# A three-layer gated graph network: order of border items changed, weight sums of layers two and three split in halves

## What was changed

Three things are moved; no arithmetic is added.

- In the border items GpSimd makes `ta_lo` T4 ahead of the low part of the state (`state_lo`); ScalarE computes the gate `r_gate(a_ps, 0, 0)` ahead of the high part of the state (`state_hi`); VectorE makes `corner_sum` ahead of the first candidate gate.
- In the first item VectorE makes the two shared sums ahead of the low parts of the last raw weights, and GpSimd makes `ln_lo(0, 1)` behind `ta_low(0, 0, T4)`.
- In the first pair the four weight sums of layers two and three are made in two halves, two sums in the odd item before and two in the item that first uses them, each with its own ScalarE copy (`forms_high`).

```diff
 # GpSimd
             def forms_low(l, k):
-                pool.wait_ge(form_hi_ready, FORMS + l)
+                pool.wait_ge(form_hi_ready, FORMS + 2 * (l - 1) + k // 2 + 1)
...
                 ta_low(0, 0, T3)
-                ln_lo(0, 1)
                 formh_low(3)
                 form_low(3)
                 ta_low(0, 0, T4)
+                ln_lo(0, 1)
                 sum_h0(0, 1, True)
...
-                state_lo(*before(p, q))
-                ta_low(p, q, T4)
+                if q in (0, ITEMS - 1):
+                    ta_low(p, q, T4)
+                    state_lo(*before(p, q))
+                else:
+                    state_lo(*before(p, q))
+                    ta_low(p, q, T4)
 # ScalarE
                 if forms:
-                    act.wait_ge(form_ready, FORMS * (forms + 1))
-                    act.activation(wx_hi[:, forms, 3:3 + FORMS, :, :], form_sb[:, :, :, :],
-                                   ACT.Copy).then_inc(form_hi_ready, 1)
+                    forms_high(forms, 0)
...
                 copy_m1n(p, q)
+                if first and q in (2, 4):
+                    forms_high(l, 2)
                 copy_m5(p, q)
...
-                state_hi(*ended, first)
-                act.wait_ge(rz11_ready, items(p, q))
-                r_gate(a_ps, 0, 0)
+                if q in (0, ITEMS - 1):
+                    act.wait_ge(h_new, items(*ended))
+                    act.wait_ge(rz11_ready, items(p, q))
+                    r_gate(a_ps, 0, 0)
+                    state_hi(*ended, first)
+                else:
+                    state_hi(*ended, first)
+                    act.wait_ge(rz11_ready, items(p, q))
+                    r_gate(a_ps, 0, 0)
...
+            def forms_high(l, k):
+                act.wait_ge(form_ready, FORMS * l + k + 2)
+                act.activation(wx_hi[:, l, 3 + k:5 + k, :, :], form_sb[:, k:k + 2, :, :],
+                               ACT.Copy).then_inc(form_hi_ready, 1)
 # VectorE
                 make_form(0, 3)
+                shared_sum(0, 0)
+                shared_sum_n(0, 0)
                 rawh_low_last()
                 raw_low_last(0)
-                shared_sum(0, 0)
-                shared_sum_n(0, 0)
...
+                if first and q in (2, 4):
+                    make_form(l, 2)
+                    make_form(l, 3)
                 dve.wait_ge(ta_lo_ready[T1], items(*ended))
...
+                if q in (0, ITEMS - 1):
+                    corner_sum(p, q)
                 dve.wait_ge(n11_ready, items(p, q))
                 gate_n(p, q, 0, 0, an_ps)
                 pre_n(p, q, 0, 0, an_ps)
...
-                corner_sum(p, q)
+                if q not in (0, ITEMS - 1):
+                    corner_sum(p, q)
                 corner_sum_n(p, q)
                 if first and q % 2 == 1 and l + 1 < LAYERS:
                     dve.wait_ge(form_lo_ready, form_count(l, FORMS))
-                    for k in range(FORMS):
-                        make_form(l + 1, k)
+                    make_form(l + 1, 0)
+                    make_form(l + 1, 1)
```

## The program it belongs to

```python
h = jnp.maximum(_layernorm(x, axis=-1), 0.0)
A = (adj != 0).astype(x.dtype)
for i in range(3):
    m = jnp.einsum('bnd,de->bne', h, weight[i])
    aggr = jnp.einsum('bst,bsd->btd', A, m)
    gi = aggr @ w_ih.T + b_ih
    gh = h @ w_hh.T + b_hh
    i_r, i_z, i_n = jnp.split(gi, 3, axis=-1)
    h_r, h_z, h_n = jnp.split(gh, 3, axis=-1)
    r = jax.nn.sigmoid(i_r + h_r)
    z = jax.nn.sigmoid(i_z + h_z)
    n = jnp.tanh(i_n + r * h_n)
    h = (1.0 - z) * n + z * h
out = x + h
```

## Baseline

| | before |
|---|---|
| median of 3 runs | 1778.93 us (1778.88 to 1782.56) |
| profiled execution | 1782.46 us, span 1780.6 us |
| granted TensorE clock, mean | 0.995 |
| busy: TensorE (PE) | 1696.5 us, 95% |
| busy: VectorE (DVE) | 1547.0 us, 87% |
| busy: ScalarE (ACT) | 1274.6 us, 72% |
| busy: GpSimd (POOL) | 1030.7 us, 58% |

### Its profile

The page is one execution under the profiler, slowest core; times in us unless marked ns, Lnnn a source line. Parts: engine busy times, 40 slices in busy tenths (PEclk is TensorE's granted clock), DMA queues, the critical chain, the costliest instruction groups (busy, mean ns, idle before and its releaser), DMA issues.

```text
span 1780.6 us, 37307 instructions
## 1 busy us (share of the span) xinstructions
PE 1696.5 (95%) x13739; PEld 1338.2 (75%) x13739; DVE 1547.0 (87%) x2801; ACT 1274.6 (72%) x2502; POOL 1030.7 (58%) x820
## 2 busy tenths in 40 slices
PE   7899999999999999999999999999999999999997
PEld 4677777777777787777777778777777877777775
DVE  7888988889898898988889898898988989888877
ACT  6677676867777777676767767677677776868674
POOL 5547466565655657566465655646556475654642
PEclk9999999999999999999999999999999999999998
DMA  5234333433243434333433333433333342433231
GB/s 156 76 73 106 73 83 92 99 91 88 62 115 76 104 81 99 74 86 89 101 89 95 60 97 94 95 84 75 103 82 97 84 107 70 86 89 75 45 78 48
DMA packets 337870, 154.80 MB, mean 87 GB/s; under 512 B 270672, under 2 KB 321104, under 8 KB 337744
## 3 DMA queue, kind: packets, MB, share of 16 engines
q1 hardware_dynamic: 337744, 152.88, 35.7%
HBM read 69.47 MB, written 16.78 MB: 48 GB/s over the span
## 4 chain that ended last, share of the span: by engine, by line
PE 31%; DVE 29%; issue 16%; POOL 14%; ACT 8%; DMA 2%; DVEq 0%; SPq 0%; ACTq 0%; POOLq 0%
PE agg_ps L1362 5%; PE agg_ps L1364 5%; POOL hT_lo L476 4%; POOL ta_lo L482 4%; DVE r_sb L985 4%; DVE r_sb L977 3%; DVE n_sb L964 3%; PE b_ps L1315 2%; POOL nat_lo L518 2%; DVE ta_sb L930 2%; DVE n_sb L970 2%; PE b_ps L1318 2%; PE b_ps L1317 2%; DVE pn_ps L1023 2%; ACT r_sb L627 2%
## 5 line engine op out<-in xcount | busy, mean ns | idle before, releaser
L482 POOL TENSOR_TENSOR ta_lo<-ta_sb,ta_hi 128x256 f16<-128x256 f32 x384 | 311.1, 812 | 158.1 <-ACT ta_hi L613 157.4
L476 POOL TENSOR_TENSOR hT_lo<-hT,hT_hi 128x1024 f16<-128x1024 f32 x95 | 202.2, 2128 | 296.3 <-ACT hT_hi L608 296.3
L1362 PE MATMUL agg_ps<-mask,nat_hi 128*128 128x512 f16 x768 | 291.3, 379 | 5.4 <-DMA nat_lo<-hT_lo 5.4
L1364 PE MATMUL agg_ps<-mask,nat_lo 128*128 128x512 f16 x768 | 291.4, 379 | 0.0
L488 POOL TENSOR_TENSOR th_lo<-th_sb,th_hi 128x512 f16<-128x512 f32 x96 | 118.3, 1233 | 260.2 <-ACT th_hi L618 260.2
L608 ACT ACTIVATE hT_hi<-hT 128x1024 f16<-128x1024 f32 x95 | 100.4, 1057 | 169.9 <-DVE hT L995 169.6
L1315 PE MATMUL b_ps<-th_hi,wh_hi 128*128 128x256 f16 x576 | 157.7, 274 | 51.7 <-POOL ta_lo L482 42.3
L627 ACT ACTIVATE r_sb<-stage,bsum,gate_unscale 128x256 f32<-128x256 f32 x96 | 57.4, 598 | 170.5 <-DVE stage L1028 170.5
L637 ACT ACTIVATE n_sb<-n_sb,bih_sb,gate_unscale 128x512 f32<-128x512 f32 (+1 forms) x193 | 155.8, 808 | 27.3 <-DVE n_sb L970 26.7
L930 DVE SCALAR_TENSOR_TENSOR ta_sb<-agg_ps,c_sb 128x256 f32<-128x256 f32 x192 | 80.6, 420 | 100.8 <-ACT agg_hi L646 99.1
L613 ACT ACTIVATE ta_hi<-ta_sb 128x256 f16<-128x256 f32 x384 | 158.1, 412 | 4.2 <-DVE ta_sb L930 3.4
(11 more groups left out here) (237 smaller groups left out, 6156.1 us busy)
## 6 DMA issues: line engine op xcount, KB each, us to landing
adj_in<-adj SPq DMA_DIRECT2D x32, 1024.0 KB, 7.8
x_in<-x SPq DMA_DIRECT2D x32, 512.0 KB, 4.1
x_out<-x SPq DMA_DIRECT2D x32, 512.0 KB, 5.0
out<-x_out SPq DMA_DIRECT2D x31, 512.0 KB, 3.2
nat_hi<-hT_hi SPq DMA_TRANSPOSE x64, 3.1
nat_lo<-hT_lo SPq DMA_TRANSPOSE x64, 3.1
stage<-w_t SPq DMA_DIRECT2D x3, 256.0 KB, 5.9
stage<-wih_t SPq DMA_DIRECT2D x2, 384.0 KB, 4.0
```

Source lines behind the costliest of these rows:

```text
L476: pool.tensor_tensor(hT_lo[m][(l + 1) % 2][:, :, :], hT[m][:, :, :], hT_hi[m][(l + 1) % 2][:, :, :], ALU.subtract).then_inc(h_lo_ready, 1)
L482: pool.tensor_tensor(ta_lo[:, k, :], ta_sb[:, k, :], ta_hi[:, k, :], ALU.subtract).then_inc(ta_lo_ready[k], 1)
L1362: pe.matmul(agg_ps[:, j, :], nat_hi[m][:, j, c, :], mask[m][:, c, :], start=c == 0, stop=False)
L1364: mm = pe.matmul(agg_ps[:, j, :], nat_lo[m][:, j, c, :], mask[m][:, c, :], start=False, stop=c == SC - 1)
```

## A guess before measuring

TensorE, busy 95% of the span, was taken to bound the kernel. Gains of 40 (border items), 3 (shared sum) and 1 us (split weight sums) made 44 us, giving 1735 us, between 1728 and 1746.

## Timing with the edit

Run time went up by 4.3%.

The changed kernel takes 1857.26 us (median of 4 runs, 1855.35 to 1860.54), the kernel before 1779.82 us beside it: a ratio of 1.0434, 95% interval 1.0413 to 1.0456. It is 4.3% slower, where 1735 us was forecast.

What follows compares the result with a forecast made beforehand.

Steps and rivals of the forecast that it cites:

- The wait for `ta_lo`, 42.3 us at 31 border items, goes: Border items: TensorE's wait for the fourth operand's low part, 42.3 us in total; 40 us counted as gained, 1.3 an item.
- The corner sum, moved ahead, is done before TensorE needs it: Border items: moved ahead of the candidate gate, it ends near 899.6, before TensorE would be ready at 900.5.
- VectorE has little idle time left and may leave small waits: Border items: the reason for counting only 40 of the 42.3 us as gained.
- The strongest way to the other side: the 1.4 us reappear as a wait for `agg_lo`, 1783 us: Next neighbour sum: VectorE and ScalarE fall behind, 1.4 us per border item, plus a slower first pair; slower had chance 0.02.
- The first pair gives 3 us by the shared sum and 1 us by the split weight sums: First pair: 3 us counted for the first item's shared sum, about 1 us in all for the split weight sums.
- the stop of 5.41 us: First item: TensorE's idling for the shared sum; about 4 us go, some returning as waits for the second graph's starting state.

## Afterwards

### Why the prediction was wrong

The main cause: in the border items the early corner sum let GpSimd's subtraction of the low part `th_lo`, and the one behind it, start sooner (by 0.85 us in the border item whose timeline was read), and there they got in front of VectorE's sums whose tensors both lie in SBUF; each of these sums then waited for a whole GpSimd subtraction. Four groups of VectorE sums went from 0.41 to 0.49 us in the mean to between 0.63 and 1.86, VectorE's busy time from 1547 to 1654 us, and TensorE waited 86 us for VectorE's low part of the neighbour sum. With the corner sum alone put back the kernel took 1752 us instead of 1857; with ScalarE's gate alone put back, 1817 us; with the whole change kept and GpSimd's `th_lo` held back by one wait until VectorE's last such sum was made, 1755 us; with GpSimd's subtractions there replaced by memsets, which read no tile (so that these low parts and the final sum are left out), 1730 us in a single run.

Point by point:

- *The wait for `ta_lo`, 42.3 us at 31 border items, goes.* Right: 1.2 us is left, in the first item. What it was worth by itself is not measured: the kernel with memsets came to 1730 us, near the forecast of 1735, but it also leaves out GpSimd's subtractions there and keeps GpSimd at work for less time.
- *The corner sum, moved ahead, is done before TensorE needs it.* Right as well: in the changed kernel TensorE waits 0.4 us in all for it. With the corner sum and ScalarE's gate at their old places and GpSimd's new order kept, TensorE waited 19.7 us for it, in 30 waits.
- *VectorE has little idle time left and may leave small waits.* This is the step that failed. It stood in the sum at 2.3 us (40 of the 42.3 us were counted as gained); measured were 86.1 us of waits for `agg_lo`, the low part of the neighbour sum, against 9.1 us before. The forecast took the lengths of VectorE's instructions from the rows of before as fixed and moved them along the time axis. Their lengths depend on what GpSimd does beside them. In the trace of before GpSimd idled 1.42 us ahead of `th_lo`, and VectorE's sums fell into this gap by luck: its last one ran at 903.16, `th_lo` began at 903.64. The earlier corner sum closed the gap.

```profile
902.43 0.47 DVE L964 SCALAR_TENSOR_TENSOR n_sb<-c22n_sb,bhn,r_sb 128x256 f32<-128x256 f32 x1
...
902.83 0.41 DVE L925 TENSOR_TENSOR th_sb<-prod_sb,th_sb 128x256 f32<-128x256 f32 x1
...
903.16 0.41 DVE L970 TENSOR_TENSOR n_sb<-c22n_sb,n_sb 128x256 f32<-128x256 f32 x1
...
903.64 1.16 POOL L488 TENSOR_TENSOR th_lo<-th_sb,th_hi 128x512 f16<-128x512 f32 x1 [1.42 <-ACT th_hi L618]
```

- The trace of before showed the effect already, in a row that the forecast passed over: in the same border item the state update on VectorE takes 2.11 us from 896.20 on, beside a GpSimd sum that ends at 897.23, and 1.22 us in the next one (915.41), where GpSimd's sum had ended at 915.04.

```profile
895.11 2.12 POOL L470 TENSOR_TENSOR prod_sb<-hT_hi,hT_lo 128x1024 f32<-128x1024 f16 x1
...
896.20 2.11 DVE L995 SCALAR_TENSOR_TENSOR hT<-n_sb,r_sb 128x1024 f32<-128x1024 f32 x1
...
915.41 1.22 DVE L995 SCALAR_TENSOR_TENSOR hT<-n_sb,r_sb 128x1024 f32<-128x1024 f32 x1
```

- The Trainium skill has the rule, in "SBUF — State Buffer", section "Who interferes with whom": a VectorE instruction with two SBUF inputs contends with a GpSimd instruction that reads SBUF, and not with one that only writes it; and in the same page's section "Summary: rules for kernel authors": whichever is issued second is blocked until the first is through. The traces agree: a sum of 0.41 us took 2.35 beside a reading subtraction of 2.31 and 0.41 beside a memset.
- *The strongest way to the other side: the 1.4 us reappear as a wait for `agg_lo`, 1783 us.* The place was right, the reason and the size were not. Most of the waits were near 3.1 or 2.3 us, more than the ones they replaced, since three sums in a row were blocked. And TensorE came back from some of them at the lower clock level; its busy time became 34.7 us longer as the mean granted clock fell from 0.995 to 0.975, and a time for that was nowhere in the sum.
- *The first pair gives 3 us by the shared sum and 1 us by the split weight sums.* Too high, and not in these parts: TensorE reaches the last item of the first pair 2.5 us sooner (the first matmul that waits for `agg_lo` is at 135.66 instead of 138.13). In the first item the stop of 5.41 us shrank to stops of 1.16 and 0.41 us, as forecast, but most of that came back, more than the 1 us allowed for it. The layer-norm low part that was moved back begins at 43.85 instead of 40.81 us, the starting state of the second graph follows late, TensorE stops 3.28 us for `th_lo`, and at the next neighbour sum 3.08 us for `agg_lo` instead of 0.98. There it is only 0.9 us ahead (59.38 instead of 60.25). No run takes the moves of the first pair apart.

What stays open: the first of VectorE's sums from SBUF in a border item meets the state's subtraction wherever ScalarE's gate is moved and GpSimd subtracts. It takes about 1.0 us or more there, and 0.42 or 0.47 us with the gate at its old place. What this one collision costs in time was not measured by itself. With the corner sum at its old place the kernel took 1752 us with the gate moved and 1758 us without, so there the move of the gate paid in spite of it.

### What to carry to other kernels

Before moving an instruction on VectorE or GpSimd, list for the stretch which instructions of VectorE take two tensors from SBUF and which of GpSimd read SBUF, and see from the timeline whether they will now meet. If a move makes GpSimd's work start earlier than it has to, hold it back: here one wait on a semaphore was worth 102 us. And where the busy time of an engine rises at the same count of instructions, compare the groups by shape first; the blocked time is inside the instruction's length and no list of waits shows it.

### What the runs showed of the hardware

- A blocked VectorE instruction shows no idle time and no releaser: the wait is inside its duration (2.35 us for a sum of 0.41). GpSimd's are blocked likewise: in one border item the changed kernel's `ta_lo` (0.67 us in the median) took 1.65 us from 933.18 on, beside the state update on VectorE that ended at 934.30.
- Not every VectorE instruction is safe beside a memset. In the kernel with memsets the mask, one tensor from SBUF to SBUF, took 2.33 us next to two of them; the masks of that run with no memset beside them took 1.23 to 1.71 us:

```profile
880.58 0.62 POOL L524 MEMSET whh_sb<- 128x640 f32 x1
...
880.83 2.33 DVE L918 TENSOR_SCALAR mask<-adj_in 128x2048 f16<-128x2048 int32 x1
...
881.15 0.93 POOL L525 MEMSET nat_lo<- 128x1008 f16 x1
```

- The clock did not follow the length of a stop alone. Behind TensorE's stop of 2.28 us that ended at 968.02 the granted clock stayed at 1.00 (967.90 to 971.50), behind that of 2.29 us that ended at 1080.28 it was 0.53 (1080.20 to 1083.80), with matmuls at the 1.2 GHz level.
